# Attention 1 turns the scores first and takes the exponent out of the turned bank

### What does this kernel compute?

```python
q = hidden_state @ Wq + bq                  # 8 x 128 x 256
k = encoder_hidden_state @ Wk + bk          # 8 x 128 x 64
v = encoder_hidden_state @ Wv + bv
scores = jnp.einsum('bkgld,bksd->bkgls', q, k) * scale + mask
attn = jax.nn.softmax(scores, axis=-1)
out = jnp.einsum('bkgls,bksd->bkgld', attn, v)
x = layer_norm(out @ Wo + bo + hidden_state) * gamma + beta
# then a bilinear layer, two attentions with 16 heads of 128, a feed-forward,
# two attentions with 16 heads of 16, and a second feed-forward
```

### What does the change do?

TensorE turns the masked scores less their maxima, and ScalarE takes the exponent while it reads the turned bank; the tile between the two is gone. ScalarE makes the masked keys in eight pieces for each sequence, spread over four steps, into a third buffer. GpSimd makes the low parts of the weight blocks. A round's scores are issued one step later. On ScalarE the results' copy stands ahead of the exponent in its step.

```diff
@@ -771,13 +771,12 @@
     GROUPS = B * NG
     SHARE = ROWS // hd
     W = 32
-    NM = 8
+    NM, NK = 8, 3
     with ExitStack() as stack:
         sb = env.scoped(stack)
         masked = sb(name + "_masked", [P, NM, 4, S])
-        probs = sb(name + "_probs", [P, 4, 4, S])
         group_mask = sb(name + "_group_mask", [P, SHARE])
-        keys = sb(name + "_keys", [P, 2, KC, SHARE, S])
+        keys = sb(name + "_keys", [P, NK, KC, SHARE, S])
         nmax = sb(name + "_nmax", [P, NM, 4])
         probsT = sb(name + "_probsT", [P, 4, 4 * S])
         results = sb(name + "_results", [P, 2, 4 * S])
@@ -790,7 +789,6 @@
         scores_up = [env.sem(f"{name}_scores_up{j}") for j in range(TILES)]
         shifted = env.sem(name + "_shifted")
         max_done = env.sem(name + "_max")
-        exp_done = env.sem(name + "_exp")
         turned = env.sem(name + "_turned")
         turned_out = env.sem(name + "_turned_out")
         pv_done = env.sem(name + "_pv")
@@ -822,6 +820,8 @@
         turn_step = {4 * last_round(b) + 11: b for b in range(B)}
         out_step = {4 * last_round(b) + 15: b for b in range(B)}
         LAST_STEP = 4 * last_round(B - 1) + 15
+        stage_step = {4 * last_round(b - 2) - 3 + 2 * c + i: (b, c, 2 * i)
+                      for b in range(2, B) for c in range(KC) for i in range(2)}
 
         uses = []
         for s in range(LAST_STEP + 1):
@@ -851,7 +851,7 @@
             for j in range(TILES):
                 wait(engine, scores_up[j], (b - 1) * RPS)
             for c in range(KC):
-                engine.tensor_tensor(keys[:, b % 2, c, :, :],
+                engine.tensor_tensor(keys[:, b % NK, c, :, :],
                                      k_all[:, c, b * S:(b + 1) * S].unsqueeze(1).to_broadcast([P, SHARE, S]),
                                      group_mask[:, :].unsqueeze(2).to_broadcast([P, SHARE, S]), ALU.mult)\
                     .then_inc(done, 1)
@@ -875,6 +875,8 @@
                     subtract_max(4 * r + j)
                 if r == 1:
                     before.pool_bias(pool)
+                if parts_after and 0 <= r - 6 < PairWeights.FIRST_PARTS:
+                    parts_after.pool_low_first(pool, r - 6)
                 if norm_after and r == last_round(4) + 5:
                     norm_after.pool_rstd(pool)
             if ahead:
@@ -895,15 +897,15 @@
                     for j in range(TILES):
                         rows = slice(ROWS * j, ROWS * (j + 1))
                         mm = pe.matmul(SB[j][:, i * n:(i + 1) * n], q_all[rows, c, b * S:(b + 1) * S],
-                                       keys[rows, b % 2, c, :, :], start=True, stop=True)
+                                       keys[rows, b % NK, c, :, :], start=True, stop=True)
                         if i == len(chunks) - 1:
                             mm.then_inc(scores_up[j], 1)
 
             def turn(g):
-                pe.wait_ge(exp_done, g + 1)
+                pe.wait_ge(shifted, g + 1)
                 bank_free(pe, "probs", g)
                 for h in range(4):
-                    mm = pe.transpose(bank_of["probs", g][:, h * S:(h + 1) * S], probs[:, g % 4, h, :],
+                    mm = pe.transpose(bank_of["probs", g][:, h * S:(h + 1) * S], masked[:, g % NM, h, :],
                                       env.ident[:, :])
                 mm.then_inc(turned, 1)
 
@@ -946,7 +948,7 @@
                 late.pe_turn(pe)
             scores(0)
             for s in range(LAST_STEP + 1):
-                if s % 4 == 0 and s // 4 + 1 < ROUNDS:
+                if s % 4 == 1 and s // 4 + 1 < ROUNDS:
                     scores(s // 4 + 1)
                 if before.deferred and s < before.STEPS:
                     before.pe_deferred(pe, s)
@@ -970,15 +972,21 @@
         @block.scalar
         def _(act):
             def exponents(g):
-                wait(act, turned, g - 3)
-                act.wait_ge(shifted, g + 1)
-                ins = act.activation(probs[:, g % 4, :, :], masked[:, g % NM, :, :], ACT.Exp)
-                ins.then_inc(exp_done, 1)
-
-            def evict_probs(g):
+
                 act.wait_ge(turned, g + 1)
                 wait(act, pv_done, g - 3)
-                act.activation(probsT[:, g % 4, :], bank_of["probs", g][:, :], ACT.Copy).then_inc(turned_out, 1)
+                act.activation(probsT[:, g % 4, :], bank_of["probs", g][:, :], ACT.Exp).then_inc(turned_out, 1)
+
+            def stage(b, c, first):
+
+                if c == 0 and first == 0:
+                    for j in range(TILES):
+                        wait(act, scores_up[j], (b - NK + 1) * RPS)
+                for j in range(first, first + SHARE // 2):
+                    ins = act.activation(keys[:, b % NK, c, j, :], k_all[:, c, b * S:(b + 1) * S], ACT.Copy,
+                                         scale=group_mask[:, j:j + 1])
+                if first > 0:
+                    ins.then_inc(staged, 1)
 
             def evict_results(r):
                 act.wait_ge(pv_done, 4 * r + 4)
@@ -998,18 +1006,18 @@
                 before.act_parts(act)
             before.act_products(act)
             for s in range(LAST_STEP + 1):
-                if s < GROUPS:
-                    exponents(s)
                 if before.deferred and s < before.STEPS:
                     before.act_deferred(act, s)
                 if s in results_step:
                     evict_results(results_step[s])
-                if 1 <= s <= GROUPS:
-                    evict_probs(s - 1)
+                if s < GROUPS:
+                    exponents(s)
+                if s in stage_step:
+                    stage(*stage_step[s])
                 if parts_after and s % 4 == 2 and 0 <= s // 4 - 4 < PairWeights.FIRST_PARTS:
                     parts_after.act_high_first(act, s // 4 - 4)
-                if s - 1 in turn_step:
-                    evict_heads(turn_step[s - 1])
+                if s in turn_step:
+                    evict_heads(turn_step[s])
                 if s == 4 * last_round(6) + 16 and ahead:
                     ahead.act_evacuate(act, 0)
 
@@ -1033,7 +1041,7 @@
                 r, j = divmod(g, TILES)
                 b = g // NG if per_sequence else 0
                 dve.wait_ge(scores_up[j], r + 1)
-                wait(dve, exp_done, g - NM + 1)
+                wait(dve, turned, g - NM + 1)
                 for h in range(4):
                     ins = dve.tensor_tensor_reduce(masked[:, g % NM, h, :], SB[j][:, h * S:(h + 1) * S], mask[:, b, :],
                                                    -1.0, HUGE, ALU.add, ALU.min, nmax[:, g % NM, h:h + 1])
@@ -1073,10 +1081,6 @@
                 for b in range(B):
                     if last_round(b) + 4 == r:
                         add_out(b)
-                if r < ROUNDS and r % RPS == RPS - 1 and r // RPS + 2 < B:
-                    stage(dve, r // RPS + 2, staged)
-                if parts_after and 0 <= r - 6 < PairWeights.FIRST_PARTS:
-                    parts_after.dve_low_first(dve, r - 6)
                 if r == last_round(4) + 4:
                     dve.wait_ge(added, B // 2)
                     if ahead:
@@ -1136,11 +1140,11 @@
         act.wait_ge(self.loaded[pair], 48)
         act.activation(hi, raw, ACT.Copy).then_inc(self.first_high, 1)
 
-    def dve_low_first(self, dve, n):
+    def pool_low_first(self, pool, n):
         pair, raw, hi, lo = self.first_part(n)
-        dve.wait_ge(self.loaded[pair], 48)
-        dve.wait_ge(self.first_high, n + 1)
-        dve.tensor_tensor(lo, raw, f32_view(hi), ALU.subtract).then_inc(self.split_done, 2)
+        pool.wait_ge(self.loaded[pair], 48)
+        pool.wait_ge(self.first_high, n + 1)
+        pool.tensor_tensor(lo, raw, f32_view(hi), ALU.subtract).then_inc(self.split_done, 2)
```

### What does the profiler show before the change?

The page is one execution under the profiler, slowest core; times in us unless marked ns, Lnnn a source line. Parts: engine busy times, 40 slices in busy tenths (PEclk is TensorE's granted clock), DMA queues, the critical chain, the costliest instruction groups (busy, mean ns, idle before and its releaser), DMA issues. The chain is left out here.

```text
span 1049.2 us, 22208 instructions
## 1 busy us (share of the span) xinstructions
PE 955.0 (91%) x7145; PEld 793.1 (76%) x7145; DVE 654.3 (62%) x2160; ACT 563.9 (54%) x1598; POOL 386.9 (37%) x451
## 2 busy tenths in 40 slices
PE   6979888899999999998999999999798798888789
PEld 5745556799899899877998999997588565665468
DVE  3277776556655666575566655658775686666592
ACT  2367875554445554424544555554241788888640
POOL 2186663223320233112133311300522987775460
PEclk9889999999999999989999999999899899999999
DMA  3330001111100111000111100000500000000001
GB/s 113 107 104 2 1 2 52 51 31 42 42 10 30 40 40 40 11 31 11 32 42 41 33 17 0 0 0 2 182 2 1 1 2 2 2 2 2 1 1 41
DMA packets 30582, 30.50 MB, mean 29 GB/s; under 512 B 2955, under 2 KB 29478, under 8 KB 30502
## 3 DMA queue, kind: packets, MB, share of 16 engines
q1 hardware_dynamic: 29158, 28.34, 8.5%
q10 hardware_dynamic: 1344, 1.15, 0.3%
HBM read 28.43 MB, written 1.05 MB: 28 GB/s over the span
## 5 line engine op out<-in xcount | busy, mean ns | idle before, releaser
L1557 ACT ACTIVATE la_probs<-bank,la_nmax 128x129 f32<-128x129 f32 x256 | 91.9, 364 | 224.8 <-DVE la_nmax L1644 224.8
L1654 DVE COPY la_probsT<-bank 128x256 f32<-128x256 f32 x128 | 53.8, 420 | 161.3 <-PE bank L1436 161.3
L1312 POOL CAST la_wo_hi<-la_wo_raw 128x512 fp32r<-128x512 f32 x16 | 9.8, 611 | 322.0 <-PE bank L89 321.8
L87 PE MATMUL bank<-la_wo_hi,la_o_lo 128*128 128x256 f32 x256 | 83.4, 326 | 1.2 <-DVE x L1675 1.2
L2320 ACT ACTIVATE at_probs<-at_masked,at_nmax 128x128 f32<-128x128 f32 x256 | 81.9, 406 | 2.5 <-DVE at_nmax L2399 2.5
L1449 PE MATMUL bank<-la_probsT,la_v 128*128 128x128 f32 x512 | 79.5, 278 | 3.1 <-DVE la_o_lo L1670 2.5
L1662 DVE TENSOR_SCALAR la_probs_n<-la_probs,la_rinv 128x129 f32<-128x129 f32 x256 | 78.1, 348 | 4.5
L1414 PE MATMUL bank<-la_kT,la_qT 128*128 128x130 f32 x512 | 79.2, 277 | 1.9 <-ACT la_qT L1540 1.0
L863 POOL TENSOR_TENSOR a_masked<-a_nmax,a_masked 128x512 f32<-128x512 f32 x64 | 65.8, 1061 | 35.7 <-DVE a_nmax L1038 35.7
L87 PE MATMUL bank<-la_w_hi,ctx_lo 128*128 128x256 f32 x256 | 72.5, 283 | 1.1 <-ACT la_v L1548 1.1
L1414 PEld LDWEIGHTS bank<-la_kT,la_qT 128*128 128x128 f32 x512 | 68.0, 190 | 6.5 <-issue 6.2
(11 more groups left out here) (307 smaller groups left out, 2924.4 us busy)
## 6 DMA issues: line engine op xcount, KB each, us to landing
la_w_raw<-in_L_xattn_wq SPq DMA_DIRECT2D x16, 256.0 KB, 2.9
la_w_raw<-in_L_xattn_wk SPq DMA_DIRECT2D x16, 256.0 KB, 3.2
la_w_raw<-in_L_xattn_wv SPq DMA_DIRECT2D x16, 256.0 KB, 3.6
la_wo_raw<-in_L_xattn_wo SPq DMA_DIRECT2D x16, 256.0 KB, 2.7
L_xattn_w_fc<-in_L_xattn_w_fc SPq DMA_DIRECT2D x2, 1024.0 KB, 12.4
L_xattn_w<-in_L_xattn_w SPq DMA_DIRECT2D x2, 1024.0 KB, 9.6
ctx_tok<-in_ctx ACTq DMA_DIRECT2D x1, 1024.0 KB, 8.1
x<-in_x SPq DMA_DIRECT2D x1, 1024.0 KB, 7.0
```

Source lines behind the costliest of these rows:

```text
L87: pe.matmul(out, ll, rh, start=start and k == 0, stop=False)
L1557: ins = act.activation(probs[:, b % 2, h, 0:S + 1], SB[b % 2][:, h * T:h * T + S + 1], ACT.Exp, bias=nmax[:, b % 2, h:h + 1], accum_out=de ...
L1654: dve.tensor_copy(probsT[:, (b - LT) % 2, :], TB[:, 0:2 * S]).then_inc(turned_out, 1)
```

### How fast was the old version?

| | |
|---|---|
| time, median of 3 (lowest to highest) | 1053.4 us (1048.18 to 1055.21) |
| profiled execution, its span | 1050.91 us, 1049.2 us |
| mean granted TensorE clock | 0.974 |
| busy from 80 to 160 us (in attention 1) | TensorE 72.02, VectorE 59.40, ScalarE 61.14, GpSimd 48.82 us |
| granted clock from 80 to 160 us | 1.00 |
| exponent, mean of one (L975) | 637 ns |
| copy of the turned bank, mean of one (L981) | 600 ns |
| difference on GpSimd, median of one (L863) | 1040 ns |
| low part of a weight block on VectorE, mean of one (L1143) | 809 ns |
| masked keys on VectorE, mean of one (L854) | 759 ns |

### Did it help?

The kernel now needs 1.4% less time.

The changed kernel takes 1036.95 us (median of four runs, 1034.77 to 1037.86) against 1050.99 us for the kernel before in all runs made beside it: a ratio of 0.986, 95% interval 0.9817 to 0.9903, so about 14 us are gone. The profiled execution took 1037.86 us, with a span of 1036.1 us and a mean granted TensorE clock of 0.973 (0.974 before).

A forecast was written before the change was run, and what follows sets the result against it. The prediction took TensorE to bound attention 1; removing 0.68 + 0.16 = 0.84 us a round over some 15 of 16 rounds saves about 12.5 us, other stages untouched, giving 1041 us, range 1035 to 1047.

The forecast's parts named there:

- TensorE bounds the stage: Attention 1, about 50 to 165 us: TensorE busy 72.0 of the 80 us between 80 and 160, clock 1.00.
- 0.68 us in a round at the values behind the results copy: Attention 1, once a round: values start 1.27 us after the turn ahead, 0.68 later than dense, their eviction queued behind that copy.
- 0.16 us at the next turn: Attention 1, each round: the turn after the stalled values loses another 0.16 us.
- what ends the stall: Attention 1: exponent becomes the eviction, so values come one step after their turn, 1.54 us when dense against some 1.31 needed.
- the reading of the later scores: Attention 1: scores come one step later, but GpSimd's first difference, some 3.2 us behind them, still precedes its turn.
- the moved keys and low parts would not slow TensorE: Attention 1: 48 staging copies of about 0.36 us leave ScalarE well below TensorE; GpSimd's six operations of about 1.04 fit under.
- The sum: Attention 1: 0.68 + 0.16 = 0.84 us a round, over some 15 of 16 rounds about 12.5 us.
- nothing else in the stage was near its limit: Attention 1: no other engine near its limit; between 80 and 160 us ScalarE has 61.1, VectorE 59.4, GpSimd 48.8.
- The feared way to the other side: Attention 1: staging ahead of exponents costs TensorE 0.5 us on each of 24 steps, 12 us back; slower by over 1%: 0.04.

### Why the predicted time held, and which step under it did not

The main cause: TensorE bounds attention 1, and before the change it stalled once in each round, between the last values of one round and the first values of the next. The first values needed two things from ScalarE in turn, the copy that empties the one results bank (0.60 us) and then the eviction of their own group (0.59 us), and TensorE had only one turn to do meanwhile. The change takes this stall away at both ends. The exponent in the turned bank takes the eviction out of the chain, as the group's weights are already there; the later scores give TensorE 1.07 us of work under the copy. TensorE's idle time from 80 to 140 us fell from 5.68 to 0.28 us. Each part does much of the work alone, and they overlap: with the scores alone issued later the kernel took 1042.1 us, with the exponent alone moved 1043.1 us, with both 1038.8 us, against 1050.4 us before; with the keys and the low parts moved as well it took 1037.0 us. In rounds late in the stage the later scores alone save 0.75 us a round (two rounds in 12.19 us for 13.68), the exponent alone 0.46 (12.77), both 0.88 (11.92).

One rival stays open. In the kernel before, ScalarE sat idle for 0.90 us ahead of the results copy at 112.00, and the turn that the eviction behind it reads had ended at 111.58 (110.92 and 0.66). By the program only the order of the two on ScalarE kept the eviction back. No run swaps them and leaves the exponent where it was, so how much of the exponent's part comes from its new place and how much from that order is not shown.

Point by point:

- That TensorE bounds the stage, and that it loses 0.68 us in a round at the values behind the results copy, and 0.16 us at the next turn, was right. Both are gone afterwards.
- The step that failed is the one on what ends the stall. The prediction put all of it down to the exponent's new place: values would come one step after their turn, 1.54 us when dense against 1.31 needed. They did so before as well: the values that stalled at 113.14 read the group turned at 110.92, one step earlier. What the new place changes is that the eviction no longer stands behind the results copy. And the step left out the one results bank, which the values also wait for. With the exponent alone moved, 0.39 of the 0.68 us stayed, with TensorE waiting 0.32 us for the results copy in every round, and the time was 1043.1 us and not the change's 1037.0.
- With it failed the reading of the later scores. The prediction counted them only as a delay that GpSimd's differences would survive. They are a part of the gain as large as the exponent's: by themselves they brought 8.3 us, the exponent by itself 7.1 us, and taking the later scores out of the change cost 8.0 us (1044.9 us).
- That the moved keys and low parts would not slow TensorE was right for the whole change: from 80 to 140 us ScalarE was busy for 43.5 us, GpSimd for 47.7. They brought no gain that can be told from the runs' spread either: with both back on VectorE the kernel took 1038.8 us, in runs that overlap with the change's. In the two traces they are worth 0.9 us of the stage (107.55 against 108.42 us), all in the first four rounds, where GpSimd runs faster without VectorE's key products beside it. Moved alone they cost 5 us (1055.4 us), since ScalarE was then in TensorE's way.
- The sum, 0.84 us in 15 rounds or 12.5 us, was near for a late round and had too many rounds. A round gained 0.88 us late in the stage, and 1.02 where ScalarE also made a weight block's high part, as the exponent had come late there; from round 4 on that made 11.7 us (93.93 against 81.29 us to the next stage, less the step of 0.94 by which scores come later). The first four rounds gained nothing: that nothing else in the stage was near its limit did not hold there, as GpSimd was busy for all 10 us from 60 to 70 us in both kernels. What the exponent's new place gives there by itself, 1.3 us counted from GpSimd's first difference, the later scores take back, 1.4 us between the changed kernel and the same with its scores early. From its first scores to the next stage's first matmul the stage got 10.7 us shorter, with first scores that took 0.95 us longer in the trace after than in the one before; the rest of the 14 us between the medians lies outside it, and no run here ties it to a cause. So that the measured time, 1037.0 us, fell near the predicted 1041 is in part luck.
- The feared way to the other side, that keys ahead of the next exponent cost TensorE 0.5 us on many steps, did not come with later scores. With the change's scores put back to their early place (1044.9 us) it did: 0.58 us in every second round, where two key copies stand ahead of the results copy.

### What carries over to other kernels?

When an engine that runs in order stalls at the same place in each round, list everything that the stalled instruction waits for, the bank that it writes to as well as the data that it reads; the profile names only what came last, and with that gone the next one shows. Then look for work of the stalled engine that can be put into the gap: moving one independent product by one step was worth as much here as shortening the chain, and cost one line. Look at the stage's first rounds by themselves: another engine set the pace there, and the same move lost 1.4 us. Work moved to an engine that the bottleneck waits for costs time, until that engine is off the bottleneck's path.

### What did the hardware show that was not expected?

- The exponent out of a PSUM bank takes no longer than the plain copy did: 595 ns for 128x512 against 600 ns, so the turn's eviction carries it at no extra time.
- GpSimd took 1271 ns for the low part of a weight block (128x512, written as fp32r), where its fp32 difference of the same shape took 1040 ns. It was off the path.
- A key copy of 128x128 on ScalarE from SBUF took 393 ns, where the heads' copy of that shape out of PSUM took 363 ns.
- With the masked keys on VectorE, two key products took 2.66 us beside GpSimd's work (61.41 us in the kernel before), and GpSimd's four differences and its addition of the bias took 4.48 and 4.98 us there; with the keys on ScalarE these took 4.03 and 4.54 us.
- After TensorE's wait of 1.64 us, which ended at 68.55 us in the changed kernel, the scores took 1.94 us in place of 1.14 and a turn 1.11 in place of 0.66; the granted clock was 0.50, the lower level of 1.2 GHz, from 70 to 72 us. With the scores back at their early place TensorE waited at most 0.90 us at a time there, and the clock stayed at 1.00 from 60 to 76 us. The kernel before had the lower level earlier, 0.50 from 56 to 62 us, after a wait of 3.75 us.
